# A four-layer graph-attention kernel: part of one layer's finish on GpSimd, transposes through five PSUM banks, and new places for side work

**Profiler page.** One profiled execution on the slowest core, in us unless ns is written; L12 is line 12 of the kernel. 1 busy time (PEld: TensorE's weight loads), 2 busy tenths in 40 slices (PEclk: granted clock), 3 DMA queues, 4 the chain that ended last, 5 costly groups with the idle time before them and its releaser, 6 DMA issues. The chain is left out here.

```text
span 5530.4 us, 89943 instructions
## 1 busy us (share of the span) xinstructions
PE 5062.0 (92%) x36012; PEld 2975.8 (54%) x36012; DVE 4204.1 (76%) x7013; ACT 4632.6 (84%) x4919; POOL 24.1 (0%) x16
## 2 busy tenths in 40 slices
PE   6789999998878999999877899999987789999997
PEld 5545666654544666665354466665535446656543
DVE  6887778776888877877588877787769887777765
ACT  6888888889887888888987888888898788888888
POOL 0000000000000000000000000000000000000000
PEclk9989999999999999999998999999999999999999
DMA  4300000000420000000051000000005100000000
GB/s 151 107 1 1 1 1 1 1 1 24 153 84 1 1 1 1 1 1 1 24 175 62 1 1 1 1 1 1 1 27 188 47 1 1 1 1 1 1 1 8
DMA packets 55390, 149.16 MB, mean 27 GB/s; under 512 B 38208, under 2 KB 38592, under 8 KB 38592
## 3 DMA queue, kind: packets, MB, share of 16 engines
q1 hardware_dynamic: 54976, 143.41, 7.6%
HBM read 139.20 MB, written 4.19 MB: 26 GB/s over the span
## 5 line engine op out<-in xcount | busy, mean ns | idle before, releaser
L1000 DVE COPY turned<-ps 128x512 f32<-128x512 f32 x1792 | 1139.7, 685 | 677.1 <-PE ps L771 675.0
L771 PE MATMUL ps<-ident,probs 128*128 128x128 f32 x10240 | 1315.9, 281 | 189.0 <-DVE turned L1000 91.0
L771 PEld LDWEIGHTS ps<-ident,probs 128*128 128x128 f32 x10240 | 1107.1, 141 | 687.3 <-issue 391.8
L875 ACT ACTIVATE probs<-ps,head_bias 128x1024 f32<-128x1024 f32 x1024 | 1138.0, 1112 | 332.0 <-PE ps L745 322.1
L884 ACT ACTIVATE probs<-probs,lowest 128x2048 f32<-128x2048 f32 x640 | 1284.1, 2006 | 4.3 <-DVE lowest L978 4.3
L785 PE MATMUL ps<-turned,nodes 128*64 128x256 f32 x10240 | 1261.2, 389 | 0.0
L745 PE MATMUL ps<-feat_t,query 64*128 64x512 f32 x4096 | 1027.5, 613 | 4.2 <-DVE lowest L1270 2.8
L785 PEld LDWEIGHTS ps<-turned,nodes 128*64 128x64 f32 x10240 | 687.7, 138 | 395.3 <-issue 118.9
L988 DVE CUSTOM_DVE_ANT_0 probs<-probs,mask,lowest 128x1024 f32<-128x1024 f32 x512 | 657.8, 1285 | 76.4 <-DVE lowest L988 3.0
L896 ACT ACTIVATE turned<-ps 128x512 f32<-128x512 f32 x768 | 452.7, 602 | 213.5 <-PE ps L771 213.4
L988 DVE CUSTOM_DVE_ANT_0 probs<-probs,mask 128x1024 f32<-128x1024 f32 x512 | 622.5, 1216 | 5.3 <-ACT probs L875 5.3
(11 more groups left out here) (145 smaller groups left out, 3877.2 us busy)
## 6 DMA issues: line engine op xcount, KB each, us to landing
adj_in<-in_adj SPq DMA_DIRECT2D x128, 1024.0 KB, 4.8
nodes<-in_x SPq DMA_DIRECT2D x8, 512.0 KB, 4.2
out<-tmp_a SPq DMA_DIRECT2D x8, 512.0 KB, 3.8
wv_sb<-in_wv SPq DMA_DIRECT2D x2, 64.0 KB, 2.2
probs<-in_wq_t SPq DMA_DIRECT2D x2, 64.0 KB, 2.5
probs<-in_wk_t SPq DMA_DIRECT2D x2, 64.0 KB, 2.4
probs<-in_bv SPq DMA_DIRECT2D x1, 128.0 KB, 3.0
w_sb<-in_w SPq DMA_DIRECT2D x2, 32.0 KB, 2.0
```

Of the source, the lines that this page charges most:

```text
L771: mm = pe.transpose(ps[:, at + u * P:at + (u + 1) * P], probs[:, r.slot(n), j * P:(j + 1) * P], ident[:])
L875: act.activation(probs[:, r.slot(n), cols], ps[:, S0 + hf * HALF:S0 + (hf + 1) * HALF], ACT.Prelu, bias=head_bias[:, s, t, head:head + 1], ...
L1000: dve.tensor_copy(turned[:, p % 2, j0:j0 + size, (n % 2) * P:(n % 2 + 1) * P], ps[:, at:at + size * P].rearrange("p (a b) -> p a b", a=siz ...
```

**Old kernel.**

- time, median of 3 runs: 5542.12 us (5539.22 to 5545.42)
- profiled execution, its own time: 5532.2 us
- its span: 5530.4 us
- granted TensorE clock, mean: 0.971 of full
- TensorE (matmul) busy: 5062.0 us, 92%
- ScalarE busy: 4632.6 us, 84%
- VectorE busy: 4204.1 us, 76%
- GpSimd busy: 24.1 us in 16 instructions

**Computes.**

```python
# x: (8, 2048, 64) f32; adj: (8, 2048, 2048) int32, about 1 in 128 set, and the diagonal
x = layernorm(x + gnn0(x, adj))   # and the same with gnn1, gnn2, gnn3

def gnn0(h, adj):                 # attention by rows
    Wh = h @ W
    e = leaky_relu((Wh @ a[:64])[:, :, None] + (Wh @ a[64:])[:, None, :], 0.2)
    p = softmax(where(adj > 0, e, -9e15), axis=-1)
    y = elu(einsum('bij,bjf->bif', p, Wh) + h @ W_res)
    return (y - mean(y)) * rsqrt(var(y) + 1e-5) * gamma + beta
# gnn1: the like, softmax over columns, slope 0.01, elu
# gnn2: 4 heads, scores q @ k.T / 8, leaky_relu 0.2, softmax over rows, mean of heads, leaky_relu 0.2
# gnn3: cosine scores x @ x.T / (norm * norm + bias) * beta, softmax over columns
```

**Modification.** The multiplication by gamma, the addition of beta and the first residual of layer 0's finish go from VectorE to a new function of GpSimd, `affine_pool`; step f = 8 and the work of f = 9 are gone from VectorE. The transposes, folds and turns of NODES take their PSUM banks from five (2 to 6) in turn instead of three (4 to 6); ATTEND keeps three. As banks 2 and 3 are also those of the second half of a LINE tile, TensorE waits, ahead of the first LINE tile, for the copies of the last NODES tile. Finish steps and operand units get new places. In LINE's operands, made during NODES, ScalarE takes unit 1 too; the units made during COSINE (COSINE's own for the second batch, and the next pair's first NODES operands) are all copied by VectorE.

```diff
@@ -107,10 +107,10 @@
 
         ps = ctx.enter_context(nc.psum_tensor("ps", [P, 8 * BANK], F32))
 
-        S0, T0, O0, C0 = 0, N, N + 3 * BANK, N
+        S0, O0, C0 = 0, N + 3 * BANK, N
         PAIRS = (0, 2 * BANK)
         SIDE = (6 * BANK, 7 * BANK)
-        TURN = 3
+        TURN_BANKS = {False: tuple(i * BANK for i in range(2, 7)), True: tuple(i * BANK for i in range(4, 7))}
 
         landed = sem("landed")
         zeroed = sem("zeroed")
@@ -219,26 +219,26 @@
 
         FINISH_SLOTS = (
             (0, 1, 1, 2, 2, 3, 4),
-            (7, 8, 8, 9, 10, 11, 12, 13, 14, 15, 16, 17, 18, 19, 20),
-            (3, 4, 5, 6, 7, 8, 9, 10, 11, 12, 13, 14, 15, 15, 15),
+            (8, 9, 9, 10, 11, 12, 13, 14, 15, 16, 17, 19, 20, 21, 22),
+            (3, 3, 4, 4, 5, 6, 7, 8, 10, 12, 12, 14, 14, 15, 15),
             (5, 6, 6, 7, 8, 9, 10, 11, 12),
             (1, 2, 3, 4, 5, 6, 7, 8, 9),
             (6, 7, 8, 9, 10, 11, 12),
-            (3, 4, 5, 6, 7, 8, 9),
-            (8, 9, 10, 11, 12, 13, 14),
+            (3, 4, 5, 8, 9, 9, 12),
+            (8, 9, 10, 11, 12, 13, 17),
         )
         TURN_SLOTS = (1, None, None, 8, 4, None, None, 6)
         UNIT_SLOTS = (
-            (12, 13, 14, 15, 16, 17, 18, 22, 23, 24, 25, 26),
-            (21, 21, 22, 22, 23, 23, 26, 26, 26, 26, 27, 27),
-            (17, 18, 19, 20, 21, 22, 23, 24, 25, 25, 26, 29),
-            (14, 15, 16, 17, 19, 20, 21, 22, 23),
-            (16, 18, 20, 22, 24, 50, 52, 54, 56),
+            (11, 12, 13, 14, 18, 19, 20, 24, 25, 29, 30, 31),
+            (23, 23, 24, 24, 25, 25, 28, 28, 29, 29, 30, 30),
+            (17, 18, 19, 20, 22, 23, 24, 25, 26, 27, 29, 32),
+            (14, 15, 17, 18, 20, 21, 22, 23, 24),
+            (16, 18, 20, 22, 24, 50, 50, 52, 54),
             (17, 19, 21, 23, 51, 53, 61, 62),
-            (13, 14, 15, 16, 19, 20, 21, 22),
-            (16, 17, 18, 19, 20, 21, 22, 23, 24, 28, 29, 30),
+            (11, 14, 15, 17, 19, 23, 26, 27),
+            (16, 17, 18, 19, 20, 21, 23, 24, 25, 28, 29, 30),
         )
-        UNITS_BY_ACT = ((0, 2, 4, 6), (0, 2, 4, 6), (), (), (0,), (), (0, 2, 4, 6), (0, 2, 4, 6))
+        UNITS_BY_ACT = ((0, 2, 4, 6), (0, 1, 2, 4, 6), (), (), (), (7,), (), ())
 
         def finish_steps(k, h):
             return [f for f, slot in enumerate(FINISH_SLOTS[k % PAIR]) if k > 0 and slot == h]
@@ -308,6 +308,18 @@
 
         fold_rows = part[:, :, :].rearrange("p t d -> p (t d)")
         held = tmp_b[:, :, :].rearrange("p t d -> p (t d)")
+
+        def affine_pool(pool, k):
+
+            at = finished_before(k - 1)
+            pool.wait_ge(finished, at + 16)
+            pool.tensor_tensor(tmp_a[:], tmp_a[:], gamma_row[:].unsqueeze(1).to_broadcast([P, T, D]),
+                               ALU.mult).then_inc(finished, 1)
+            pool.wait_ge(finished, at + 17)
+            pool.tensor_tensor(tmp_a[:], tmp_a[:], beta_row[:].unsqueeze(1).to_broadcast([P, T, D]),
+                               ALU.add).then_inc(finished, 1)
+            pool.wait_ge(finished, at + 18)
+            pool.tensor_tensor(tmp_a[:], nodes[:, (k - 1) % 2], tmp_a[:], ALU.add).then_inc(finished, 1)
 
         def norms_pool(pool, k):
 
@@ -470,16 +482,6 @@
                     dve.scalar_tensor_tensor(tmp_a[:], tmp_a[:], -1.0, tmp_b[:], ALU.add, ALU.add).then_inc(finished, 1)
                 elif 3 <= f <= 7:
                     norm_vector(dve, at + 4, f - 3, tmp_a[:])
-                elif f == 8:
-                    dve.wait_ge(finished, at + 16)
-                    dve.tensor_tensor(tmp_a[:], tmp_a[:], gamma_row[:].unsqueeze(1).to_broadcast([P, T, D]),
-                                      ALU.mult).then_inc(finished, 1)
-                    dve.wait_ge(finished, at + 17)
-                    dve.tensor_tensor(tmp_a[:], tmp_a[:], beta_row[:].unsqueeze(1).to_broadcast([P, T, D]),
-                                      ALU.add).then_inc(finished, 1)
-                elif f == 9:
-                    dve.wait_ge(finished, at + 18)
-                    dve.tensor_tensor(tmp_a[:], own, tmp_a[:], ALU.add).then_inc(finished, 1)
                 elif 10 <= f <= 14:
                     norm_vector(dve, at + 19, f - 10, own)
             elif layer == LINE:
@@ -706,8 +708,9 @@
                 for key, at in ((("fold", g), SIDE[0]), (("back", g), SIDE[1])):
                     self.at[key], self.freed[key] = at, None
                 for g, (key, reader) in enumerate(order):
-                    self.at[key] = T0 + (g % TURN) * BANK
-                    self.freed[key] = order[g - TURN][1] if g >= TURN else None
+                    self.at[key] = TURN_BANKS[self.heads][g % len(TURN_BANKS[self.heads])]
+                    back = g - len(TURN_BANKS[self.heads])
+                    self.freed[key] = order[back][1] if back >= 0 else None
 
             def await_bank(self, pe, key):
 
@@ -1062,8 +1065,9 @@
 
         class Columns:
 
-            def __init__(self, q, cosine):
-                self.q, self.cosine = q, cosine
+            def __init__(self, rows, cosine):
+                q = rows.q
+                self.rows, self.q, self.cosine = rows, q, cosine
                 self.k0 = q * PAIR + (6 if cosine else 2)
                 self.steps = 2 * T
                 self.n0 = q * (4 * T) + (2 * T if cosine else 0)
@@ -1148,6 +1152,9 @@
                 if n == 0:
                     if cosine:
                         pe.wait_ge(r_leaky, r.rows_before * 2)
+                    else:
+                        for c in range(4):
+                            pe.wait_ge(*r.rows.evacuated(2 * T - 1, c))
                     for u in (-2, -1):
                         pe.wait_ge(*out_by_unit[r.k0, units_before(r.k0) + u])
                     items(0)
@@ -1346,7 +1353,9 @@
 
         layers = []
         for q in range(B // 2):
-            layers += [Rows(q, False), Columns(q, False), Rows(q, True), Columns(q, True)]
+            for heads in (False, True):
+                rows = Rows(q, heads)
+                layers += [rows, Columns(rows, heads)]
 
         def in_turn(eng, rows, columns):
 
@@ -1390,6 +1399,8 @@
             @block.gpsimd
             def _(pool):
                 for q in range(B // 2):
+                    for k in (q * PAIR + 1, q * PAIR + 2):
+                        affine_pool(pool, k)
                     for k in (q * PAIR + 6, q * PAIR + 7):
                         norms_pool(pool, k)
```

**Estimate beforehand.** The prediction took VectorE to bound NODES, ScalarE to bound COSINE and no engine to stand out in LINE. COSINE 17, NODES 19 and LINE 4 sum to 40 us, 5542 - 40 = 5502 us, between 5477 and 5529.

**Effect.** New time over old: 0.9844, so faster.

The changed kernel takes 5455.85 us (median of 4 runs, 5454.37 to 5458.04) against 5542.97 us for the kernel before: ratio 0.9844, 95% interval 0.9827 to 0.9861, 87 us faster.

What follows compares the result with a forecast made beforehand.

Steps and rivals of the forecast that it cites:

- LINE, forecast 4 us: In LINE, half of VectorE's freed time shows, less about 1 us for a new wait: 1 us a pair, 4 us.
- VectorE's 3.7 us a pair: In LINE, the second finish's moved operations free 3.7 us of VectorE, of which about half shows.
- NODES, forecast 19 us: In NODES, VectorE relief of 17 us plus 8 us of fewer waits, less perhaps 6 us for GpSimd: net 19 us.
- relief of VectorE: In NODES, three moved operations of 1.22 us each, and unit 1's 0.7 us, leave VectorE: 17 us over four pairs.
- less waiting behind TensorE: In NODES, five banks cut VectorE's own 6.2 us of waits behind TensorE, perhaps 2 us a pair: 8 us.
- GpSimd's traffic: In NODES, GpSimd's traffic beside VectorE takes back perhaps 6 us.
- set the pace: In NODES, VectorE, busy 180.1 of 200 us, was said to be the limiting engine.
- COSINE, forecast 17 us: In COSINE, ScalarE loses 22 us of copies; VectorE has room but some come late, so 17 us is counted.
- the 22 us of copies: In COSINE, ScalarE loses 6.1 us of copies a pair, 3.7 in the last: 22 us.
- The strongest way to be slower: GpSimd over 4 us per operation makes VectorE wait; with mutual slowing, 8 finishes give back 64 us: 5566 us; slower 0.06.
- ATTEND, called untouched and two thirds of the span: The ATTEND stage, two thirds of the span, was said not to be touched by the change.

**Why the prediction was wrong: waits in LINE, not work.**

The direction was right (faster, 0.86), the size was under half: 40 us forecast, 87 measured. The main cause of the measured gain is that new places for finish steps and operand units took waits between engines out of LINE, and, together with five banks, out of NODES; GpSimd had no part that can be seen. With the changed tables alone (new places and the new split of copies; three banks, and the three operations on VectorE) the kernel took 5471.67 against 5547.19 us, 76 us less, and with the banks too, still without GpSimd, 5446.86 against 5539.68, 93 us less.

- **LINE, forecast 4 us, measured 42: the step that failed.** It makes 38 of the 47 us that were missing. The prediction said that no engine stands out in LINE, and so credited half of VectorE's 3.7 us a pair. That three engines were each busy about 80% of the time was read as a balance; it was the sign of three engines that wait for each other in turn. In one tile of each pair ScalarE stood 6.2 to 7.6 us before the Square of the second layernorm, whose input came at the end of five VectorE operations; and where two operand units stood in one place, they held up a product of TensorE and ScalarE behind it. Both showed in the waits before the change. New places for the finish alone made LINE 18.6 us shorter over four pairs, and with new places for the units too it was 36.0 us shorter (5512.98 us against 5547.19), though VectorE did all that it did before. The last 6 us came with the rest of the tables (608.3 us in LINE).
- **NODES, forecast 19 us, measured 28, for other reasons.** The prediction counted 17 us for relief of VectorE, 8 for less waiting behind TensorE, and took 6 off for GpSimd's traffic. The relief isn't there: moving the three operations to GpSimd, and nothing else, made the kernel 13 us slower (5552.62 against 5539.68), with NODES 14 us longer. In the changed kernel VectorE's masks and mask-add lost 4.3 us beside GpSimd in each pair, where 3.7 us were saved. The prediction priced this at 1.5 us a pair. Nor did VectorE's work set the pace, as the prediction had it: in the second pair it is busy 189.0 of 216 us before and 186.2 of 205 us after. In exchange the wait behind TensorE was worth far more than 8: with the places new, five banks made NODES 27 us shorter (842.5 to 815.7). ScalarE and VectorE both stood behind transposes that could not run ahead, and only VectorE's share had been counted; ScalarE's wait for transposes in the second pair went from 22.0 to 11.8 us.
- **Banks and places pay together.** Banks alone gave NODES 10 us, places alone 7, both 34, where unchanged code differs by up to 6 from trace to trace. The kernel's time says it too: banks alone left it as it was (5544.8 us against 5539.68, ratio 1.0002), and with the new places they took the ratio from 0.9867 to 0.9835. With five banks TensorE no longer stands behind VectorE's copies; in the old places later waits take much of that back (tile 27 grew by 2.1 us, and ScalarE's waits at the Squares by 5.6 us in the second pair). Which of the moved steps and units does that was not tried singly and stays open.
- **COSINE, forecast 17 us, measured 16.** ScalarE set the pace there, busy 193 of 200 us, and 16 of the 22 us of copies taken off it came back. In the second pair its busy time in the stage fell by 5.0 us (192.7 to 187.7) and the stage by 4.6 (198.3 to 193.7). Where one engine is nearly full, counting its work came close. But the copies were not tried apart from COSINE's new places, so that they are the cause is argued and not shown.
- **The strongest way to be slower** that the prediction named was GpSimd over 4 us for each operation, and VectorE in line behind it. Half of that did happen: the last of the three took 4.29 us in NODES, 9.9 us in all. With the places of before VectorE stood 2.2 us for it; in the new places it did not wait, as the next step stands nearly two tiles behind.
- **ATTEND, called untouched and two thirds of the span.** It is 57% of the span (3167.8 of 5530.4 us), and the tables do change it a little: three operand units move, and one copy goes from ScalarE to VectorE and one the other way. No run tries this alone. ATTEND takes 3174 to 3177 us with the new tables and 3168 to 3185 us with the old, so no effect can be seen.

The Trainium skill, "GPSIMD Engine Reference", section 4.1 (Engine selection), advises VectorE for elementwise work on a tile and calls GpSimd about two times slower for operations with two inputs. The traces agree: such an operation on 128x1024 elements takes GpSimd 2.37 us undisturbed, VectorE 1.22.

**What to carry to other kernels.**

Where no engine is full in a stage, list each engine's waits tile by tile before pricing the work that moves: a tile of 12 us among tiles of 3.9 is worth more than any operation in it. Place a step on an in-order engine a tile behind what feeds it, and one operand unit in one place. An operation moved to an idle engine is only saved if it doesn't slow what it runs beside; try the move by itself.

**What the runs showed of the hardware.**

How much GpSimd and VectorE hold each other up hangs on what VectorE does at the time. In NODES, beside GpSimd's 128x1024 operations, VectorE's mask (int32 to 8 bits, both in SBUF) took 2.44 us instead of 1.22, and the mask-add with two SBUF inputs 4.43 instead of 2.28. The ends show that the two engines took turns: GpSimd's multiplication by gamma ended at 1541.93 us, VectorE's mask at 1543.02, GpSimd's addition of beta at 1545.22, the mask-add at 1547.37, GpSimd's residual at 1549.59, VectorE's next mask at 1550.68. From one end to the next is 1.1 us for a mask, 2.2 for the mask-add and 2.2 for an operation of GpSimd, a little under what each takes by itself (1.22, 2.28, 2.37). So each of them stood until the other engine's operation was done, and then ran at its usual speed. The durations are the same within 0.02 us in all four pairs.

In LINE a 128x64 scaling that takes 0.25 us by itself stood until GpSimd's operation ended, again in all four pairs (2.17 to 2.19 us):

```profile
1627.31 2.36 POOL L319 TENSOR_TENSOR tmp_a<-tmp_a,beta_row 128x1024 f32<-128x1024 f32 x1
1629.75 2.37 POOL L322 TENSOR_TENSOR tmp_a<-nodes,tmp_a 128x1024 f32<-128x1024 f32 x1
...
1627.55 2.17 DVE L1264 TENSOR_SCALAR v_norm<-mixed,inv 128x64 f32<-128x64 f32 x1
1629.64 1.21 DVE L1277 CUSTOM_DVE_ANT_0 turned<-ps,turned 128x1024 f32<-128x1024 f32 x1
```

GpSimd's addition of beta ran there until 1629.67, the scaling until 1629.72. LINE's own mask step, with one input in PSUM, took its usual 1.21 us beside GpSimd, and GpSimd's residual needed 2.37 us there where it took 4.29 beside the mask-add and a mask in NODES. The Trainium skill, "GPSIMD Engine Reference", section 1 (Specifications), names contention at SBUF between GpSimd and VectorE instructions in a two-port mode or with two SBUF inputs. The traces agree for the mask-add, which has two SBUF inputs, and for LINE's mask step, which has one and is not held up; in which mode the mask and the scaling ran, no run here shows.
